# Loops written out, a second attention without the preparation of a fifth group, and the next layer's mix in a place of its own

**Trace summary.** One profiled execution on the slowest core, in us unless ns is written; L12 is line 12 of the kernel. 1 busy time (PEld: TensorE's weight loads), 2 busy tenths in 40 slices (PEclk: granted clock), 3 DMA queues, 4 the chain that ended last, 5 costly groups with the idle time before them and its releaser, 6 DMA issues.

```text
span 1530.8 us, 30603 instructions
## 1 busy us (share of the span) xinstructions
PE 1336.7 (87%) x11514; PEld 1122.3 (73%) x11538; DVE 928.1 (61%) x2077; ACT 579.8 (38%) x1043; POOL 480.0 (31%) x553
## 2 busy tenths in 40 slices
PE   5899999999698999999887776589998889987997
PEld 4677787878587888888665564368877677766997
DVE  5864828365567675666467767756555355544774
ACT  3261624425343233322364442125552255542232
POOL 0270524316374323333334453211110031110332
PEclk9999999998898999999787877799998999996998
DMA  5100000020310211111500000000000000000000
GB/s 200 56 1 1 15 0 14 1 86 4 111 56 30 83 42 69 55 61 51 173 2 2 1 1 1 1 0 18 25 15 1 0 15 15 14 1 1 14 14 28
DMA packets 20413, 48.88 MB, mean 32 GB/s; under 512 B 4761, under 2 KB 11681, under 8 KB 19041
## 3 DMA queue, kind: packets, MB, share of 16 engines
q1 hardware_dynamic: 20320, 47.64, 8.9%
HBM read 45.40 MB, written 2.23 MB: 31 GB/s over the span
## 4 chain that ended last, share of the span: by engine, by line
PE 38%; issue 33%; DVE 13%; POOLq 5%; POOL 5%; ACT 3%; DVEq 2%; DMA 0%; ACTq 0%
PE d_bank L974 7%; PE s_pair L974 6%; PE a_bank L974 5%; PE t_pair L974 3%; PE t_pair L1253 2%; PE s_pair L1253 2%; PE s_pair L1093 2%; POOLq L932 2%; PE d_bank L1093 2%; POOLq L832 1%; DVE xn L1708 1%; PE s_pair L1129 1%; POOL rstds L825 1%; PE t_pair L1137 1%; DVE work_q L1884 1%
## 5 line engine op out<-in xcount | busy, mean ns | idle before, releaser
L1783 DVE TENSOR_REDUCE cmxs<-s_pair 128x8 f32<-128x1024 f32 x96 | 117.2, 1220 | 65.9 <-PE s_pair L1129 64.7
L1137 PE MATMUL t_pair<-work_q,work_k 32*128 32x128 f32 x1536 | 152.8, 317 | 0.0
L1129 PE MATMUL s_pair<-work_k,work_q 32*128 32x256 f32 x768 | 117.3, 426 | 35.6 <-DVE cmxs L1783 18.8
L1137 PEld LDWEIGHTS t_pair<-work_q,work_k 32*128 32x128 f32 x1536 | 128.1, 205 | 2.2
L846 POOL TENSOR_TENSOR work_k_r<-work_k,work_k_r 128x512 fp32r<-128x512 f32 x56 | 74.1, 1322 | 156.7 <-ACT work_k_r L1520 156.7
L1129 PEld LDWEIGHTS s_pair<-work_k,work_q 32*128 32x128 f32 x768 | 76.0, 202 | 51.4 <-issue 36.5
L825 POOL TENSOR_TENSOR rstds<-nv,minus_half 128x4 f32<-128x4 f32 x31 | 33.6, 1085 | 253.2 <-DVE nv L1694 253.1
L875 POOL TENSOR_TENSOR prob<-prob,rden 128x512 f32<-128x512 f32 x64 | 66.7, 1041 | 100.8 <-DVE rden L1800 100.2
L1520 ACT ACTIVATE work_k_r<-work_k 128x512 fp32r<-128x512 f32 x56 | 35.4, 632 | 148.0 <-DVE work_k L1893 128.5
L1134 PE MATMUL t_pair<-c_hi 12*128 12x128 bf16 x768 | 89.2, 229 | 1.8 <-ACT c_hi L1444 1.6
L910 POOL TENSOR_TENSOR c_hi<-cmxs,ones 128x16 bf16<-128x16 f32 x48 | 10.9, 227 | 201.6 <-DVE cmxs L1783 201.4
(11 more groups left out here) (545 smaller groups left out, 4279.6 us busy)
## 6 DMA issues: line engine op xcount, KB each, us to landing
x_hi<-coef_rows SPq DMA_DIRECT2D x16, 512.0 KB, 3.6
c_hi<-coef_rows SPq DMA_DIRECT2D x16, 512.0 KB, 3.8
ctxT<-in_ctxT SPq DMA_DIRECT2D x12, 512.0 KB, 3.5
w_ffn<-in_w SPq DMA_DIRECT2D x3, 1024.0 KB, 7.0
w_ffn<-in_w SPq DMA_DIRECT2D x1, 2304.0 KB, 8.4
work_v<-in_ctx SPq DMA_DIRECT2D x4, 512.0 KB, 3.9
w_ffn<-in_we SPq DMA_DIRECT2D x1, 2048.0 KB
out<-x SPq DMA_DIRECT2D x4, 512.0 KB, 3.0
```

The costliest lines, as they stand in the source:

```text
L1129: mm_s = pe.matmul(s_pair[:, e, f * 256:(f + 1) * 256].rearrange("p (e k) -> p e k", e=2), qT[strip(r), f, seq], kTm[strip(r), f, :, seq], ...
L1137: mm_t = pe.matmul(t_pair[:, e, m * P:(m + 1) * P], kTm[strip(r), f, m % 2, seq_t], qT[strip(r), f, seq_t], start=False, stop=True)
L1783: dve.tensor_reduce(cmxs[:, j // 2 % 2, 2 * (j % 2):2 * (j % 2) + 2, :], s_pair[:, :, :].rearrange("p e (m k) -> p e m k", m=4), AX.X, ALU.max
```

**Old kernel.**

| what | value |
|---|---|
| time, median of 3 runs | 1527.48 us (1521.78 to 1527.66) |
| the profiled execution: own time | 1532.57 us |
| the profiled execution: span | 1530.8 us |
| TensorE matmul busy | 1336.7 us (87%) |
| VectorE busy | 928.1 us (61%) |
| ScalarE busy | 579.8 us (38%) |
| GpSimd busy | 480.0 us (31%) |

**Task.**

```python
def _L1_xattn_ref(x, y, wq, wk, wv, wo, ln_gamma, ln_beta):
    def bit_linear(x, w):
        xn = _rms_norm(x)
        xq = _ste(xn, _act_quant(xn))
        wq = _ste(w, _weight_quant(w))
        return jnp.einsum('bni,oi->bno', xq, wq)
    ...
    q, k, v = bit_linear(x, wq), bit_linear(y, wk), bit_linear(y, wv)   # 16 query heads, 8 key heads
    ...
    out = softmax(q k^T) v
    out = layernorm(out) * ln_gamma + ln_beta
    return bit_linear(out, wo)

def _L1_ffn_ref(x, W_r, W_k, W_v, mu_r, mu_k):
    x_prev = x shifted by one token
    xr = mu_r * x + (1.0 - mu_r) * x_prev
    xk = mu_k * x + (1.0 - mu_k) * x_prev
    r = sigmoid(xr @ W_r.T)
    k_act = square(relu(xk @ W_k.T))
    return r * (k_act @ W_v.T)

x = x + tanh(g_xattn[1]) * _L1_xattn_ref(_layernorm(x), ctx, ...)
x = x + tanh(g_ffn[1]) * _L1_ffn_ref(_layernorm(x), ...)
```

**Patch.** The diff.

Every segment is written out for each of its groups, so no hardware loop is left and each group's number is a constant. Phase 2 gets a segment `third`, which normalises group 0 for phase 3 and leaves out the norm and quantisation of a fifth group; the last step no longer has that layer norm. The transposes of the quantised context read it where it lies. The preparation of phase 3 stands two slots earlier in the last step, xr and xk lie in w_attn, and the mix has one wait less.

```diff
-        ahead = {2: [("ln", 2)], 4: [("qx", 0), ("qx", 1)], 5: [("qx", 2), ("cc", 2)], 6: [("qx", 3)],
+        ahead = {2: [("ln", 2)], 4: [("qx", 0), ("qx", 1)], 5: [("qx", 2)], 6: [("qx", 3)],
                  7: [("xqt", 2), ("cqt", 2), ("scales", 2)]}
...
+        if part == "third":
+            ahead = {2: [("ln", 2)]}
...
-            ahead = {0: [("ln", 0), ("ln", 1)], 1: [("ln", 2)], 2: turn, 3: [("diff",), ("ln", 0, 1), ("ln", 1, 1)],
-                     5: [("mix",), ("ln", 2, 1)]}
+            ahead = {0: turn, 1: [("diff",), ("ln", 0, 1), ("ln", 1, 1)], 3: [("mix",), ("ln", 2, 1)]}
...
-    order = [("cc", 1), ("xqt", 1), ("cqt", 1), ("scales", 1)] if phase == 2 and part == "begin" else []
+    order = [("xqt", 1), ("cqt", 1), ("scales", 1)] if phase == 2 and part == "begin" else []
...
-            self.normed = {"begin": 1, "first": 2, "second": 3, "loop": (i + 2) % NG, "last": 0}[seg.part]
+            self.normed = {"begin": 1, "first": 2, "second": 3, "third": 0, "loop": (i + 2) % NG, "last": 0}[seg.part]
...
-        for part, first, count in parts + [("loop", loop, NG - 1 - loop), ("last", NG - 1, 1)]:
+        third = [("third", NG - 2, 1)] if p == 2 else []
+        for part, first, count in parts + [("loop", loop, NG - 1 - loop - len(third))] + third + [("last", NG - 1, 1)]:
...
-def steps(engine, segs):
+def steps(segs):
 
     for seg in segs:
-        if seg.part == "loop":
-            with engine.Fori(seg.first, NG - 1) as i:
-                yield seg.step(i)
-        else:
-            yield seg.step(seg.first)
+        for i in range(seg.first, seg.first + seg.count):
+            yield seg.step(i)
...
-        xr = work_q[:, 0:KT * GT].rearrange("p (k n) -> p k n", k=KT)
-        xk = work_q[:, 1024:1024 + KT * GT].rearrange("p (k n) -> p k n", k=KT)
+        xr = w_attn[:, 2048:3072].rearrange("p (k n) -> p k n", k=KT)
+        xk = w_attn[:, 3072:4096].rearrange("p (k n) -> p k n", k=KT)
...
-                        src = xq if stage == "xqt" else cq
+                        src = xq if stage == "xqt" else cq_all[:, st.ahead(at[0])]
...
-                            pe.wait_ge(cq_copied, st.i + at[0] + 1)
+                            pe.wait_ge(cq_read, st.i + at[0] + 1)
...
-                    elif stage == "cc":
-
-                        act.activation(cq[:, :, :], cq_all[:, st.ahead(at[0])], ACT.Copy).then_inc(cq_copied, 1)
...
-                        if ph == 2:
-                            dve.wait_ge(t_full, pair(st, PAIRS - 1, 0) + 1)
```

More of the change, by code:

```diff
@@ L272, with __init__ @@
 class Segment:
-    def __init__(self, phase, part, order, first_step, a_base, d_base, root_base):
-        self.phase, self.part, self.order, self.first = phase, part, order, first_step
+    def __init__(self, phase, part, order, first_step, count, a_base, d_base, root_base):
+        self.phase, self.part, self.order, self.first, self.count = phase, part, order, first_step, count
         self.a_base, self.d_base, self.root_base = a_base, d_base, root_base
@@ L356, in normalised @@
     def normalised(self):
-        return self.phase * NG + self.i + 2 + (1 if self.following > 2 else 0)
+        return self.phase * NG + self.i + 2
 def plan(phases):
     order = [("ln", 0), ("ln", 1), ("ln", 2), ("w0", 0), ("xt", 0, 1), ("xt", 1, 1), ("x0",), ("w0", 1), ("c0",), ("w0", 2)]
-    segs = [Segment(-1, "start", order, NG - 1, 0, 0, 0)]
+    segs = [Segment(-1, "start", order, NG - 1, 1, 0, 0, 0)]
     a, d, roots = segs[0].na, segs[0].nd, 0
@@ L371, in plan @@
         loop = {0: 1, 1: 1, 2: 1, 3: 2}.get(p, 0)
-        for part, first, count in parts + [("loop", loop, NG - 1 - loop), ("last", NG - 1, 1)]:
+        third = [("third", NG - 2, 1)] if p == 2 else []
+        for part, first, count in parts + [("loop", loop, NG - 1 - loop - len(third))] + third + [("last", NG - 1, 1)]:
             following = p + 1 if part == "last" else p
-            seg = Segment(p, part, stages(p, part, following if following < phases else 8), first, a, d, roots)
+            seg = Segment(p, part, stages(p, part, following if following < phases else 8), first, count, a, d, roots)
             a += count * seg.na
@@ L498, in flamingo_kernel @@
         o_featT = head_out[:, :, 4:6, :]
-        xq, cq = (w_attn[:, j * 512:(j + 1) * 512].bitcast(BF16).rearrange("p (b f) -> p b f", b=GB) for j in (0, 1))
+        xq = w_attn[:, 0:512].bitcast(BF16).rearrange("p (b f) -> p b f", b=GB)
         xqT, cqT = (w_attn[:, j * 512:(j + 1) * 512].bitcast(BF16).rearrange("p (k n) -> p k n", k=KT) for j in (2, 3))
@@ L653, in flamingo_kernel @@
         pick_ready = sem("pick_ready")
-        cq_read, cq_copied = sem("cq_read"), sem("cq_copied")
+        cq_read = sem("cq_read")
         bo_added = sem("bo_added")
@@ L677, in both @@
         def both(st):
-            return slice(0, 2) if (st.phase, st.part) == (2, "loop") else slice(1, 2)
+            return slice(0, 2) if st.phase == 2 and st.part in ("loop", "third") else slice(1, 2)
         def expert(st, e):
@@ L867, in _ @@
                                pattern=[[1, E0], [-1, E0]], channel_multiplier=0).then_inc(consts, 1)
-            for st in steps(pool, [seg for seg in segs if seg.phase == 0]):
+            for st in steps([seg for seg in segs if seg.phase == 0]):
                 for stage, *at in st.seg.order:
@@ L886, in _ @@
                     take_root(st, stage, at)
-            for st in steps(pool, [seg for seg in segs if seg.phase == 1]):
+            for st in steps([seg for seg in segs if seg.phase == 1]):
                 for stage, *at in st.seg.order:
@@ L899, in _ @@
                 pool.memset(vh[:, :, :, HD + 1:32], 0.0).then_inc(v_ones, 1)
-            for st in steps(pool, [seg for seg in segs if seg.phase > 1]):
+            for st in steps([seg for seg in segs if seg.phase > 1]):
                 ph, i = st.phase, st.i
@@ L982, in _ @@
             pe.wait_ge(consts, 1)
-            for st in steps(pe, segs):
+            for st in steps(segs):
                 ph = st.phase
@@ L1398, in _ @@
         def _(act):
-            for st in steps(act, segs):
+            for st in steps(segs):
                 ph = st.phase
@@ L1662, in _ @@
                 dve.drain()
-            for st in steps(dve, segs):
+            for st in steps(segs):
                 ph, i = st.phase, st.i
@@ L1932, in _ @@
                         b, n = at
-                        if ph == 2 and st.part in ("loop", "last") and b == 0:
+                        if ph == 2 and st.part in ("loop", "third", "last") and b == 0:
                             dve.wait_ge(tail_read, 2 * i)
@@ L1962, in _ @@
                         elif k == 1:
-                            if (ph, st.part) == (2, "loop"):
-                                ts(nvs[:, 0, :], mv[:, :, 1], 1.0 + RMS_EPS, LN_EPS * RMS_EPS, ALU.mult, ALU.add)
+                            if ph == 2 and st.part in ("loop", "third"):
+                                rms = quantised(st)
+                                ts(nvs[:, 0, :], mv[:, :, 1], 1.0 + RMS_EPS if rms else 1.0,
+                                   LN_EPS * RMS_EPS if rms else LN_EPS, ALU.mult, ALU.add)
                             ts(nvs[:, 1, :], mvt[:, :, 1], LN_EPS, None, ALU.add).then_inc(var_ready, 1)
```

**Predicted.** In the second attention TensorE was taken to wait for others, with VectorE's work heavy there. Joints 5, third group 1.5, last group 2 and hand-over 2.5 sum to 11 us, less 1 for reopened slack: 1517 us, range 1504 to 1528.

**Outcome.** About level: a run takes 0.44% less time than it did.

The changed kernel takes 1519.88 us in the median of 8 runs (1517.97 to 1522.42), the kernel before 1527.36 us in 8 runs beside it (1521.78 to 1532.56). The ratio is 0.9956, with a 95% interval of 0.9935 to 0.9978: about 6.7 us are gone by the ratio (7.5 us between the medians). The profiled execution took 1522.42 us; its span is 1520.7 us.

A forecast was written before the change was run, and what follows sets the result against it.

The forecast's parts named there:

- The joints of the loops: Loop joints in three phases: eleven back edges go and wait counts become constants; five TensorE stalls counted as gone, 5 us.
- The third group's step: Second attention, third group: a fifth group's useless norm, quantisation and scales go, 2 to 4 us of VectorE work; 1.5 us counted.
- ScalarE's copies of the quantised context: Second attention: ScalarE's copies were taken as not waited for, so nothing was counted for them.
- The last step's norm: Second attention, last group: a whole layer norm moves one group ahead, 2 to 4 us of VectorE work; 2 us counted.
- The hand-over: Second attention into the next layer: the mix stops waiting for work_q and runs earlier, the following tail moves up; about 2.5 us.
- The forecast's own rival: Earlier mix and difference land among reductions TensorE awaits, and written-out instructions stall their engines: 1537 us; chance of slower 0.11.

**Why the prediction was right in direction and range and wrong in two of its four terms.**

The forecast was 1517 us, 10.4 us below the kernel before; measured were 1519.88 us and a ratio of 0.9956, 6.7 us. The direction held and the time lies in the range of 1504 to 1528 us. That is luck in part: the range is 24 us wide, two of the four terms, 7.5 of the 11 us summed, gave 0.5 us and a loss of 1.1 us, and what the other two gave above their forecast made up for some of it.

**The main cause.** The gain lies in the last steps of layer 1's attention, on VectorE and TensorE: the preparation of a group that doesn't exist, and a layer norm done a second time in the last step's place, are gone. From the update of x for the second group to that for the third the time fell from 43.1 to 39.0 us. With the hand-over to the next layer as it was, it fell to 37.9 us; with the last step's norm put in as well, to 40.3 us. So the norm is worth 2.4 us and the rest 2.8 us, of which 2.0 us lie where the transposes of the fifth group had stood, and the new hand-over takes 1.1 us back. (The rest is 4.3 us if it is measured from the 44.5 us that the stretch takes with the loops written out and nothing else.) With hardware loops kept, the gain was still there (ratio 0.9963).

**The joints of the loops: 5 us forecast, 0.5 us measured.** This step failed. Writing the loops out, and nothing else, gave 0.9997 (0.9980 to 1.0015). The reasoning was that TensorE's idle time with no visible releaser, 1.9 us once and 1.7 us in two waits, belonged to back edges; three such waits of 3.6 us in all were read, and five of 5 us counted. Both rows stand unchanged in the kernel without a loop. "Issue" in a row of waits says only that the profile shows no releaser, and a row that counts waits of one line says nothing of where they lie; their places in time, or whether straight-line parts have them too, would have told. Writing the loops out alone took 1793 instructions away (30603 to 28810), and hardly any time. The Trainium skill (Advanced Engine Details and Errata, "Control Flow Timing") gives about 108 ns for a compare-and-branch; by that figure eleven back edges come to an estimated 1.2 us, which the interval here neither shows nor shuts out.

**The third group's step: 1.5 us forecast, for a norm, a quantisation and scales.** Too small, and wrong in what carries it. With the quantisation alone put back, the stretches came out 0.2 and 0.0 us longer (44.2 and 37.9 us), so VectorE's and GpSimd's share of it lay in the shadow of other waits. What counted is work that the forecast didn't name, in TensorE's order ahead of the next scores: 16 transposes (1.10 us) and two copies of them by ScalarE (1.94 us), for which those scores waited 1.74 us. Without them and the scales the reduction of those scores comes 6.39 us after the update of x instead of 8.42 us, which is 2.0 us. Transposes, copies and scales weren't put back by themselves; the 2.8 us are what is left when the norm is in place and the fifth group is not, and 0.8 us of it have no place shown. ScalarE's copies of the quantised context, counted as nothing, were put back in no run either.

**The last step's norm: 2 us forecast, 2.4 us measured.** This step held: with the norm put back VectorE had 4.4 us more to do, and a good half of that reached the end of the stretch.

**The hand-over (the preparation of the next layer, two slots earlier in the last step): 2.5 us gain forecast, 1.1 us loss measured.** This step failed. The wait that it was read from did vanish: TensorE's 3.53 us for the update of x are gone, and behind the mean square of the attention's output the moved mix gives 1.7 us. But the move brought two things to the front. The difference (1.88 us) and a root (1.01 us) went ahead of GpSimd's last scaling and shifting of the attention's output, for which VectorE then waited 7.07 us (5.75 with the hand-over as it was), and the mean square began 2.8 us later in its stretch. And the mix, which had lain partly in the shadow of TensorE's transposes and product (908.46 to 912.54 with the old hand-over), now lies ahead of the quantisation that those wait for: 7.54 us (2.17 with the hand-over as it was). With the difference and the root one slot later VectorE's wait fell to 4.25 us and the stretch from 39.0 to 37.8 us. The forecast's own rival had the place right, that the difference lands among work that others await, but named reductions that TensorE awaits and not GpSimd's scaling and shifting.

**What stays open.** The stretch from the second to the third update gives 4.1 us of the 6.7. A further 2.0 us appear between the first and second group's updates (46.1 to 44.1 us), but every other kernel run here has 44.0 to 44.2 us there, that with the loops written out and nothing else among them, so no run ties them to the change. That kernel has 44.5 us in the second stretch instead, and measured from it the second stretch alone gives 5.5 us; so the parts of the gain are known to 1 or 2 us only. The price of the new hand-over may also be larger than 1.1 us: with the hand-over as it was, the kernel timed at 0.9907, with a quantisation more at 0.9930 and with a norm more at 0.9935, each below the changed kernel's 0.9956, although the last one's stretch is 1.3 us longer. Where these microseconds lie isn't shown.

**What to carry to other kernels.**

An early start for work whose buffer came free is worth only what it uncovers: look at every engine that the moved work crosses, and ask what stands behind it there. Here GpSimd's 2.9 us ahead of a chain cost 2.8 us, while a wait of 3.5 us that was removed gave 1.7. A loop's back edges are to be priced by an experiment or by stalls that straight-line parts lack, and work for an iteration that doesn't exist is to be priced engine by engine: here its quantisation on VectorE and GpSimd cost 0.2 us, while 2.0 us came free where its transposes had stood, ahead of scores that VectorE awaited.

**What the runs showed of the hardware.**

A GpSimd operation can hold VectorE up. VectorE's square-and-sum over 128x256 took 0.43 us in the changed kernel and 2.08 us with the difference one slot later, where it began 0.08 us behind GpSimd's 1.88 us subtraction; it ended 0.28 us after that. The Trainium skill (SBUF — State Buffer, "SBUF: two separate sides") says that the port pair which both share is an exclusive lock: between a VectorE operation with two inputs in SBUF and a GpSimd one that reads SBUF, whichever starts first keeps it for its whole instruction. The trace agrees: the square-and-sum takes its tensor as both inputs and lost 1.65 us to a subtraction with 1.80 us still to run.

TensorE's granted clock (levels of 1.2 and 2.4 GHz) isn't the same from run to run of nearly one program. Take 28 us where phase 4 passes into phase 5, first in the kernel with its loops written out alone, then in the kernel before (window, then PE, PEld, DVE, ACT, POOL busy, granted clock, DMA share, GB/s):

```profile
1134.00:1162.00 28.00, 23.26 (x178) 20.21 (x176) 10.82 (x45) 7.40 (x11) 1.06 (x2) 0.51 0.00 1
```

```profile
1142.00:1170.00 28.00, 22.45 (x200) 19.88 (x201) 13.72 (x57) 7.69 (x14) 2.02 (x2) 0.76 0.01 1
```

The clock is 0.51 in the one, so nearly all of it at the lower level, and 0.76 in the other, about half at either. In the 44 us ahead TensorE was busy for 41.5 and 41.9 us at a clock of 1.00. In the 28 us 178 of TensorE's products are recorded instead of 200, and phases 4 and 5 take 201.1 us instead of 198.2, though their work is the same. So a short stretch around the edit was a better ruler than the whole trace, and even that came out at 43.1 and 44.5 us for the same work, at clocks of 0.74 and 0.65.
